# A recommendation tower: sample products in two parts of a tile, a ninth table looked up by one-hot products, and four id buffers

## The chip, the core and the metric

The kernel runs on one core of a Trainium2 chip. The metric is the device time of one execution in microseconds (us). An "engine" is one of the core's five queues of instructions: PE (TensorE, with its weight loads as PEld), DVE (VectorE), ACT (ScalarE), POOL (GpSimd) and SP (SyncE). They wait for each other by semaphores.

## What is computed

For 2048 samples there is a dense vector of 128 numbers and one row of 128 numbers from each of 26 tables, chosen by the sample's ids. The 27 vectors of a sample are multiplied with each other, the 351 products above the diagonal go with the dense vector through three layers (the dense vector enters twice).

```python
e = jnp.stack([tbl_0[ids[:, 0]], tbl_1[ids[:, 1]], ...], axis=1)
combined = jnp.concatenate((dense_features[:, None, :], sparse_features), axis=1)
interactions = jnp.einsum('bfd,bgd->bfg', combined, combined)
iu, ju = jnp.triu_indices(F + 1, k=1)
interactions_flat = interactions[:, iu, ju]
z = jnp.concatenate((dense_features, interactions_flat), axis=1)
...
h = jnp.concatenate([z, r_dense_features], axis=1)
h = jnp.maximum(h @ W_top1 + b_top1, 0.0)      # 607 -> 512
h = jnp.maximum(h @ W_top2 + b_top2, 0.0)      # 512 -> 256
y = h @ W_top3                                 # 256 -> 1
```

One table has 125,000 rows, eight have 12,500, ten 1,250 and seven 1,000.

## The kernel before

A **tile** is 128 samples (16 tiles), a **block** two tiles. The 27 vectors of a tile's samples stand in `feats`, 128 numbers down the partitions, one column for each slot of each sample, 32 columns a sample (27 slots and five of zeros). `feats` has room for four tiles.

A **lookup** serves the eight small tables (`SMALL`; seven of 1,000 rows, one of 1,250). VectorE compares the ids with row numbers to make one-hot matrices (`one_hot`, L444; eight or ten of 125x256). PE multiplies them with the table, which is held in two parts, `table_hi` and `table_lo` (`look_up`, L559): 16 matmuls, or 20 for the table of 1,250 rows. A lookup gives one table's rows of a whole block, and ACT empties it into `feats` (`empty_lookup`, L322). At the start each table is loaded, rounded by ACT (`round_table`, L314), and its second part is made by VectorE (`second_part`, L450).

A **gather** serves one of the eighteen other tables for one tile: an indirect DMA that POOL issues (L301), 128 rows. The eighteen gathers of a tile make five **chunks** of 4, 4, 4, 4 and 2. `rows` has room for six chunks, so POOL waits ahead of chunk q until PE has turned chunk q - 6. A **turn** (`turn_rows`, L570) is PE's transposing of a chunk, a matmul per table, into one of three banks called `side`, which lookups use too; ACT empties it (`empty_turn`, L329).

The **products** of a tile (`products`, L588) are taken for four samples at a time, a **group**: two matmuls of 64x54. In the trace each of these stands twice, as do the matmuls of the layers. A tile has four **parts** of eight groups. ACT reads a part (`read_products`, L346) from one of two buffers in four instructions, one for each sample of a group, into `diag`; VectorE brings the tile's products into rows of samples (`make_table`, L458 to L468) as `pairs`, PE turns these (`turn_pairs`, L599), and ACT copies them. The first layer (L607 with the pairs, L609 with the dense vector), the second (L618) and the third (L626) follow.

The order on PE is written out. With s counting the quarters of a tile t, in which four lookups of the next block also lie:

```python
for t in range(LAST):
    for s in range(SEGS):
        products(t, s)
        if s == 0 and t >= 2:
            third_layer(t - 2)
        for k in TURNS_AT[s]:          # chunks 0 | 1 | 2 | 3 and 4
            turn_rows(t + 1, k)
        look_up(...)                   # one lookup of the next block
        ...                            # s 1: turn_pairs, s 2: first_layer, s 3: second_layer
```

ACT's and VectorE's loops follow the same order. SP issues the loads, among them the ids of each lookup (`load_wanted`), seven lookups ahead in a ring of eight buffers.

Of the kernel before, what the change touches and what calls it, by code (L numbers as in the profile page):

```python
# [11 lines left out]
P = 128  # L12
# [10 lines left out]
SMALL = (10, 13, 17, 19, 21, 23, 24, 25)  # L23
SMALL_ROWS = (1000,) * 7 + (1250,)
LARGE = tuple(f for f in range(N_TABLES) if f not in SMALL)
# [4 lines left out]
NS, NG = len(SMALL), len(LARGE)  # L30
SLOTS = 1 + NS + NG
ORDER = (0,) + tuple(1 + f for f in SMALL) + tuple(1 + f for f in LARGE)
LOOKUPS = BLOCKS * NS
# [6 lines left out]
SEG_GROUPS = GROUPS // SEGS  # L40
BANK_GROUPS = 4
SEG_BANKS = SEG_GROUPS // BANK_GROUPS


W = P // GS
FT = P * W
# [27 lines left out]
WANTED = 8  # L74
# [3 lines left out]
def lookup_at(t, s):  # L78

    u = SEGS * (t % 2) + s  # L80
    return (t // 2 + 1) * NS + u if u < NS and t // 2 + 1 < BLOCKS else None
# [5 lines left out]
def side_order():  # L87

    sides = []
    for v in range(NS):  # L90
        sides.append(("look", v))
        if v in TURN_AFTER:
            sides.append(("turn", TURN_AFTER[v]))
    for t in range(LAST):
        for s in range(SEGS):
            sides += [("turn", NC * (t + 1) + k) for k in TURNS_AT[s]]
            if (v := lookup_at(t, s)) is not None:
                sides.append(("look", v))
    return {side: n for n, side in enumerate(sides)}
# [6 lines left out]
def arrivals(q):  # L106

    return sum(16 * CHUNK[i % NC][1] for i in range(q % SLOTS_OF_ROWS, q + 1, SLOTS_OF_ROWS))


def tower_program(nc, gather_ids, small_ids, dense_cols, dense_rows, small_tables, large_tables,
                  w_pairs, w_dense, w_dense2, w2, w3, b1, b2, y):
    ctx = ExitStack()
    with ctx:
# [12 lines left out]
        first_ids = sb("first_ids", [NS, BS], I32)  # L127
        first_ids_f = sb("first_ids_f", [NS, BS], F32R)
# [19 lines left out]

        side = [ctx.enter_context(nc.psum_tensor(f"side{i}", [P, BANK], F32)) for i in range(SIDES)]
        prod = [ctx.enter_context(nc.psum_tensor(f"prod{i}", [P, SEG_BANKS * BANK], F32)) for i in range(2)]  # L150
# [10 lines left out]
        raw_in = [sem(f"raw_in{i}") for i in range(NS)]  # L161
# [11 lines left out]
        hi_ready = [sem(f"hi_ready{i}") for i in range(NS)]  # L173
        lo_ready = [sem(f"lo_ready{i}") for i in range(NS)]
# [24 lines left out]
        def slots_of(t):  # L199
            return feats[:, t % FEAT_TILES * FT:(t % FEAT_TILES + 1) * FT].rearrange("d (b w) -> d w b", w=W)  # L200

        def raw_table(k):
            if CH[k] == MAX_CH:
# [10 lines left out]
        def tail_bank(n):  # L214
            return prod[n // SEG_BANKS][:, (n % SEG_BANKS) * BANK:(n % SEG_BANKS) * BANK + P]

# [13 lines left out]
        def _(sp):  # L230
            def load_wanted(v):
                if v >= WANTED:
                    sp.wait_ge(onehot_ready, v - WANTED + 1)
                sp.dma_start(wanted[v % WANTED][:, :],
                             small_ids[v // NS:v // NS + 1, v % NS, :].broadcast_to([P, BS]))\
# [16 lines left out]
            sp.dma_start(first_ids[:, :], small_ids[0]).then_inc(first_ids_in, 16)  # L252
            for k in range(NS):
# [8 lines left out]
            sp.dma_start(w1_sb[0:PR, 0:PC * H1].rearrange("p (c n) -> p c n", c=PC),  # L262
                         w_pairs.rearrange("c p n -> p c n")).then_inc(w_in, 16)
# [4 lines left out]
            sp.dma_start(b2_sb[:, :], b2).then_inc(w_in, 16)  # L268
            for t in range(TILES):
                for s in range(SEGS):  # L270
                    v = lookup_at(t, s)
                    if v is not None and v + WANTED - 1 < LOOKUPS:
                        load_wanted(v + WANTED - 1)
# [10 lines left out]
        def _(gp):  # L284
# [8 lines left out]
            for t in range(TILES):  # L293
                if t == 1:
                    gp.wait_ge(ids_rest_in, 16)
                for k, (g, m) in enumerate(CHUNK):
# [3 lines left out]
                    for f in range(m):  # L300
# [5 lines left out]
        def _(act):  # L306
            def copy_first_ids(v):
                act.wait_ge(first_ids_spread, v // 2 * 2 + 2)
                nc.scalar.activation(wanted[v][0:CP, :].bitcast(F32), spread_ids(v), ACT.Copy)\
# [6 lines left out]
            def empty_lookup(v):  # L316
                act.wait_ge(look_full, v + 1)
                if v == NS:
                    for k in range(NS):
                        act.wait_ge(lo_ready[k], 1)  # L320
                at = v // NS % 2 * JT * FT
                nc.scalar.activation(feats[:, at:at + JT * FT].rearrange("d (b w) -> d w b", w=W)[:, 1 + v % NS, :],  # L322
                                     look_bank(v)[:, 0:BS], ACT.Copy)\
                    .then_inc(side_read, 1)

            def empty_turn(t, k):
                q, (g, m) = NC * t + k, CHUNK[k]
                act.wait_ge(turn_full, q + 1)
                nc.scalar.activation(slots_of(t)[:, 1 + NS + g:1 + NS + g + m, :],  # L329
                                     turn_bank(q)[:, 0:m * P].rearrange("d (f b) -> d f b", f=m), ACT.Copy)\  # L330
                    .then_inc(side_read, 1)

            def place_dense(t):
                act.wait_ge(dense_in[t % DENSE], 16 * (t // DENSE + 1))
                nc.scalar.activation(slots_of(t)[:, 0, :].rearrange("d (n s) -> d n s", s=GS),
                                     dense[t % DENSE][:, :].rearrange("d (s n) -> d n s", s=GS), ACT.Copy)\
                    .then_inc(dense_placed, 1)

            def read_products(t, s):
                act.wait_ge(prod_full, SEGS * t + s + 1)  # L340
                if s == 0 and t >= 2:
                    act.wait_ge(table_made, t - 1)
                for i in range(GS):
                    part = slice(i * W, (i + 1) * W)
                    both = prod[s % 2][part, 0:SEG_GROUPS * HALF_COLS].rearrange("p (g r) -> p g r", g=SEG_GROUPS)
                    last = nc.scalar.activation(  # L346
                        diag[t % 2][part, s * SEG_GROUPS * SLOTS:(s + 1) * SEG_GROUPS * SLOTS]
                        .rearrange("p (g r) -> p g r", g=SEG_GROUPS),
                        both[:, :, i % HALVES * SLOTS:(i % HALVES + 1) * SLOTS], ACT.Copy)
# [43 lines left out]
            round_table(6)  # L393

            for t in range(LAST):
                for s in range(SEGS):
                    read_products(t, s)
# [7 lines left out]
                    if (v := lookup_at(t, s)) is not None:  # L405
# [4 lines left out]
            copy_result(LAST - 2)  # L410
# [337 lines left out]
```

## Time and profile before

| | |
|---|---|
| median of three runs | 497.05 us (496.47, 497.05, 499.03) |
| profiled execution | 496.88 us, of which the span of the trace 495.1 |
| granted TensorE clock, mean | 0.931 of full speed |
| busy: PE, POOL, DVE, ACT | 81%, 56%, 49%, 45% of the span |
| traffic from HBM | 33.41 MB, 68 GB/s over the span |

The span runs from the first to the last instruction that the profiler recorded. Times in the trace count from the span's start. A busy PE is not PE at its peak: its matmuls are pipelined, and an instruction's duration reaches beyond the start of the next, so intervals are better taken from start to start. "issue" as a releaser means that the profile shows nothing for which the engine waited.

### The profile page before, as it was taken

The numbers are of one execution on the slowest core, as the hardware profiler recorded it, in microseconds if no ns is written. First come the engines' busy times: TensorE is split into PE (matmuls) and PEld (weight loads), VectorE is DVE, ScalarE is ACT, GpSimd is POOL, SyncE is SP. The second block draws the span as 40 slices with busy tenths as digits, with TensorE's granted clock in tenths as the row PEclk, the third lists the DMA queues.
The fourth block names the chain that finished last, engine by engine and source line by source line (L and its number), as shares of the span: only waits on it lengthen the run. The fifth ranks groups of instructions, "written<-read, shape, count | busy, mean of one in ns | idle before, by whom it ended". The sixth has DMA issues, their size and how long they took to land.

```text
span 495.1 us, 10537 instructions
## 1 busy us (share of the span) xinstructions
PE 400.5 (81%) x4300; PEld 361.4 (73%) x4300; DVE 242.2 (49%) x682; ACT 222.4 (45%) x473; POOL 277.8 (56%) x296
## 2 busy tenths in 40 slices
PE   8619775878878977897888888789888879888998
PEld 7518664777767867786787778578776868778887
DVE  6228954427265272637437362744626364462242
ACT  3124444344525545353444435354543535454672
POOL 6755676556656655664665566566556656655000
PEclk9777898899998999899998989989897999979999
DMA  8922722222323231222312122232222211111000
GB/s 201 265 89 72 189 66 66 64 54 64 72 60 68 59 67 49 73 68 54 76 52 69 49 72 65 57 75 62 60 54 70 65 44 44 49 44 39 7 3 0
DMA packets 24603, 34.11 MB, mean 69 GB/s; under 512 B 8589, under 2 KB 18341, under 8 KB 24556
## 3 DMA queue, kind: packets, MB, share of 16 engines
q0 software_dynamic: 9216, 18.89, 14.9%
q1 hardware_dynamic: 13260, 14.41, 11.9%
q8 instruction: 34, 0.56, 0.5%
q10 hardware_dynamic: 2080, 0.15, 0.4%
q14 instruction: 13, 0.11, 0.1%
HBM read 33.41 MB, written 0.01 MB: 68 GB/s over the span
## 4 chain that ended last, share of the span: by engine, by line
PE 64%; issue 13%; another core or an unknown queue 11%; ACT 9%; DVE 2%; DMA 1%; SPq 0%; ACTq 0%; DVEq 0%
PE side L559 25%; PE prod L588 13%; PE mlp L607 8%; PE side L570 7%; PE mlp L618 5%; ACT diag L346 4%; ACT feats L329 3%; PE mlp L609 3%; PE mlp L626 2%; DMA feats<-in_tbl 1%; DVE onehot L444 1%; ACT feats L322 1%; PE mlp L599 1%; ACT table_hi L314 1%
## 5 line engine op out<-in xcount | busy, mean ns | idle before, releaser
L301 POOL DMA_INDIRECT rows<-in_tbl,ids x288 | 276.9, 961 | 179.3 <-PE side L570 70.6
L444 DVE TENSOR_SCALAR onehot<-wanted,row_no 125x256 fp32r<-125x256 int32 (+1 forms) x528 | 163.9, 381 | 85.8 <-PE side L559 38.3
L346 ACT ACTIVATE diag<-prod 32x216 f32<-32x216 f32 x256 | 87.6, 342 | 213.7 <-remote 156.0
L559 PE MATMUL side<-onehot,table_hi 125*128 125x256 f32 x496 | 142.6, 316 | 26.8 <-issue 12.0
L559 PE MATMUL side<-onehot,table_lo 125*128 125x256 f32 x496 | 137.5, 306 | 7.8 <-issue 7.1
L559 PEld LDWEIGHTS side<-onehot,table_hi 125*128 125x128 f32 x496 | 105.4, 213 | 30.3 <-issue 30.1
L559 PEld LDWEIGHTS side<-onehot,table_lo 125*128 125x128 f32 x496 | 105.7, 213 | 14.2 <-issue 13.8
L588 PE MATMUL prod<-feats 128*64 128x54 f32 x2048 | 84.0, 232 | 21.0 <-issue 16.2
L472 DVE TENSOR_SCALAR h<-mlp,b_sb 128x128 f32<-128x128 f32 x86 | 24.9, 345 | 151.6 <-remote 108.1
L588 PEld LDWEIGHTS prod<-feats 128*64 128x64 f32 x2048 | 72.4, 145 | 33.3 <-issue 21.9
L329 ACT ACTIVATE feats<-side 128x512 f32<-128x512 f32 (+1 forms) x80 | 76.8, 1002 | 1.2
L570 PE MATMUL side<-ident,rows 128*128 128x128 f32 x288 | 51.3, 296 | 16.2 <-issue 15.1
L322 ACT ACTIVATE feats<-side 128x256 f32<-128x256 f32 x64 | 41.0, 644 | 41.3 <-remote 24.7
L570 PEld LDWEIGHTS side<-ident,rows 128*128 128x128 f32 x288 | 32.9, 146 | 25.8 <-issue 22.3
L607 PE MATMUL mlp<-pairs_t,w_sb 117*128 117x128 f32 x360 | 50.3, 275 | 1.3 <-ACT pairs_t L354 0.9
L607 PEld LDWEIGHTS mlp<-pairs_t,w_sb 117*128 117x128 f32 x360 | 45.0, 191 | 2.6 <-issue 1.4
L458 DVE STREAM_TRANSPOSE table<-diag 128x864 f32<-128x864 f32 x16 | 30.7, 1918 | 4.7 <-ACT diag L346 4.7
L618 PE MATMUL mlp<-h,w_sb 128*128 128x128 f32 x240 | 29.2, 275 | 0.0
L618 PEld LDWEIGHTS mlp<-h,w_sb 128*128 128x128 f32 x240 | 28.1, 192 | 0.0
L609 PE MATMUL mlp<-dense,w_sb 128*128 128x128 f32 x120 | 23.2, 274 | 0.0
L554 PE MATMUL side<-onehot,feats 125*128 125x256 f32 x64 | 18.5, 454 | 5.0 <-issue 5.0
L626 PE MATMUL mlp<-h,w_sb 128*1 128x128 f32 x60 | 11.5, 270 | 12.3 <-issue 12.3
(51 smaller groups left out, 140.5 us busy)
## 6 DMA issues: line engine op xcount, KB each, us to landing
wanted<-in_small_ids SPq DMA_DIRECT2D x56, 128.0 KB
rows<-in_tbl,ids POOLq DMA_INDIRECT x288
feats<-in_tbl SPq DMA_DIRECT2D x7, 448.0 KB
dense<-in_dense_rows SPq DMA_DIRECT2D x16, 64.0 KB
w_sb<-in_w_pairs SPq DMA_DIRECT2D x1, 702.0 KB
table<-in_tbl SPq DMA_DIRECT2D x1, 560.0 KB
w_sb<-in_w SPq DMA_DIRECT2D x1, 512.0 KB
feats<-in_tbl SPq DMA_DIRECT2D x7, 52.0 KB
```

The costliest lines, as they stand in the source:

```text
L301: gp.indirect_dma_start(rows[:, q % SLOTS_OF_ROWS, f * D:(f + 1) * D], None, large_tables[g + f], bass.IndirectOffsetOnAxis(ap=ids[:, t, g ...
L322: nc.scalar.activation(feats[:, at:at + JT * FT].rearrange("d (b w) -> d w b", w=W)[:, 1 + v % NS, :], look_bank(v)[:, 0:BS], ACT.Copy)\
L329: nc.scalar.activation(slots_of(t)[:, 1 + NS + g:1 + NS + g + m, :], turn_bank(q)[:, 0:m * P].rearrange("d (f b) -> d f b", f=m), ACT.Copy)\
L346: last = nc.scalar.activation(diag[t % 2][part, s * SEG_GROUPS * SLOTS:(s + 1) * SEG_GROUPS * SLOTS] .rearrange("p (g r) -> p g r", g=SEG_ ...
L444: made = nc.vector.tensor_scalar(onehot[v % 2][:, c - row_nos_at(h), :], wants, row_no[:, c:c + 1], None, ALU.is_equal)
L458: nc.vector.transpose(by_row[:, :, 0:SLOTS].rearrange("p i j -> p j i"), diag[t % 2][:, :].rearrange("p (n j) -> p j n", j=SLOTS)).then_in ...
L559: last = nc.tensor.matmul(look_bank(v)[:, 0:BS], part_of(part, k)[:, c * D:(c + 1) * D], onehot[v % 2][:, c, :], start=(c == 0 and part is ...
L570: last = nc.tensor.transpose(turn_bank(q)[:, f * P:(f + 1) * P], rows[:, q % SLOTS_OF_ROWS, f * D:(f + 1) * D], ident[:, :])
L588: last = nc.tensor.matmul(prod[s % 2][h * HALF:(h + 1) * HALF, g * HALF_COLS:(g + 1) * HALF_COLS], half, half.rearrange("d (s w) -> d s w" ...
L607: nc.tensor.matmul(mlp[:, n * P:(n + 1) * P], w1_sb[0:PR, c * H1 + n * P:c * H1 + (n + 1) * P], pairs_t[:, c * P:(c + 1) * P], start=(c == ...
L609: last = nc.tensor.matmul(mlp[:, n * P:(n + 1) * P], w1_sb[:, PC * H1 + n * P:PC * H1 + (n + 1) * P], dense[t % DENSE][:, :], start=False, ...
L618: last = nc.tensor.matmul(mlp[:, n * P:(n + 1) * P], w2_sb[:, c * H2 + n * P:c * H2 + (n + 1) * P], h1[:, c * P:(c + 1) * P], start=(c == ...
```

## The change

A tile's products are taken in two parts of 16 groups, at s = 0 and s = 2, and ACT reads each in four instructions of twice the size. A ninth small table (number 22, 1,250 rows) is looked up in the six middle blocks: the lookup is the second at s = 0 of the odd tiles. For the tiles of these blocks the fifth chunk gathers one table, in the first and the last block two as before. The ids have four buffers in place of eight. In `feats` two samples now stand as a pair of 59 columns (27 slots, five zeros, 27 slots; `TWO`) in place of 64, which makes room. The ninth raw table is loaded into the place of the first layer's weights, so that SP's load of these waits for the table's second part. The third layer's weights are spread over 128 columns, its result standing 128 times. In the last tile the turn of the pairs of the tile before stands between the parts.

```diff
-SMALL = (10, 13, 17, 19, 21, 23, 24, 25)
+SMALL = (10, 13, 17, 19, 21, 23, 24, 25, 22)
+SMALL_ROWS = (1000,) * 7 + (1250,) * 2
+LARGE = tuple(f for f in range(N_TABLES) if f not in SMALL) + SMALL[-1:]
+NT, NG = len(SMALL), len(LARGE)
+NS = NT - 1
+LOOK_AT = ((0,), (1,), (2,), (3,), (4, NS), (5,), (6,), (7,))
+def tables_of(b):
+    return tuple(k for ks in LOOK_AT for k in ks if k < NS or 0 < b < BLOCKS - 1)
-BANK_GROUPS = 4
+PARTS = 2
+PART_SEGS = SEGS // PARTS
+PART_GROUPS = GROUPS // PARTS
+BANK_GROUPS = 8
-FT = P * W
+TWO = W + SLOTS
+FT = TWOS * TWO + 8
-WANTED = 8
+WANTED = 4
+def lookups_at(t, s):
+    b = t // JT + 1
+    return [LOOK_NO[b, k] for k in LOOK_AT[SEGS * (t % JT) + s] if (b, k) in LOOK_NO]
+def gathers_of(t, k):
+    return CHUNK[k][1] - (k == NC - 1 and 0 < t // JT < BLOCKS - 1)
...
+            sp.wait_ge(lo_ready[NS], 1)
             sp.dma_start(w1_sb[0:PR, 0:PC * H1].rearrange("p (c n) -> p c n", c=PC),
                          w_pairs.rearrange("c p n -> p c n")).then_inc(w_in, 16)
...
                 for i in range(GS):
                     part = slice(i * W, (i + 1) * W)
                     last = nc.scalar.activation(
-                        diag[t % 2][part, s * SEG_GROUPS * SLOTS:(s + 1) * SEG_GROUPS * SLOTS]
+                        diag[t % 2][part, r * PART_GROUPS * SLOTS:(r + 1) * PART_GROUPS * SLOTS]
...
-                for g in range(SEG_GROUPS):
+                for g in range(PART_GROUPS):
+                    to = (g // BANK_GROUPS) * BANK + (g % BANK_GROUPS) * HALF_COLS
                     for h in range(HALVES):
-                        at = t % FEAT_TILES * FT + (s * SEG_GROUPS + g) * P + h * HALF
+                        at = t % FEAT_TILES * FT + ((r * PART_GROUPS + g) * HALVES + h) * TWO
...
-                    last = nc.tensor.matmul(mlp[0:1, 0:P], w3_sb[:, c:c + 1], h2[:, c * P:(c + 1) * P],
+                    last = nc.tensor.matmul(mlp[:, 0:P], w3_sb[:, c:c + 1].broadcast_to([P, P]), h2[:, c * P:(c + 1) * P],
...
-                    products(t, s)
+                    if s % PART_SEGS == 0:
+                        products(t, s // PART_SEGS)
...
-                    if (v := lookup_at(t, s)) is not None:
+                    for v in lookups_at(t, s):
                         look_up(v)
...
             third_layer(LAST - 2)
+            turn_pairs(LAST - 1)
             products(LAST, 1)
-            turn_pairs(LAST - 1)
-            products(LAST, 2)
-            products(LAST, 3)
```

How it moves the rows on PE, first before the change, from the first layer of a tile (s = 2) over s = 3 to the turn of the next tile's chunk 0:

```order
L609 MATMUL mlp<-dense,w_sb 128x128
L588 MATMUL prod<-feats 64x54 x16
L570 MATMUL side<-ident,rows 128x128 x6
L559 MATMUL side<-onehot,table_hi 128x256
...
L618 MATMUL mlp<-h,w_sb 128x128 x8
L588 MATMUL prod<-feats 64x54 x16
L626 MATMUL mlp<-h,w_sb 1x128 x2
L570 MATMUL side<-ident,rows 128x128 x4
```

And the same stretch of PE after the change:

```order
L664 MATMUL mlp<-dense,w_sb 128x128
L625 MATMUL side<-ident,rows 128x128 x5
L614 MATMUL side<-onehot,table_hi 128x256
...
L673 MATMUL mlp<-h,w_sb 128x128 x8
L644 MATMUL prod<-feats 64x54 x32
L681 MATMUL mlp<-h,w_sb 128x128 x2
L625 MATMUL side<-ident,rows 128x128 x4
```

The products no longer stand ahead of the turns of chunks 3 and 4 (five matmuls in place of six), nor ahead of chunk 1; those of s = 3 and s = 1 stand behind those of s = 2 and s = 0.

On ACT, a tile before the change, from the emptying of chunk 0 at s = 0 to the read at s = 3:

```order
L329 ACTIVATE feats<-side 128x4x128
L322 ACTIVATE feats<-side 128x256
L346 ACTIVATE diag<-prod 32x216 x4
L329 ACTIVATE feats<-side 128x4x128
L335 ACTIVATE feats<-dense 128x128
L322 ACTIVATE feats<-side 128x256
L354 ACTIVATE pairs_t<-mlp 117x384
L346 ACTIVATE diag<-prod 32x216 x4
L329 ACTIVATE feats<-side 128x4x128
L322 ACTIVATE feats<-side 128x256
L346 ACTIVATE diag<-prod 32x216 x4
```

And after it, in an odd tile of a middle block (L368 empties a lookup, L375 a turn, L393 reads products):

```order
L375 ACTIVATE feats<-side 128x4x64x2
L368 ACTIVATE feats<-side 128x2x64x2 x2
L375 ACTIVATE feats<-side 128x4x64x2
L383 ACTIVATE feats<-dense 128x64x2
L368 ACTIVATE feats<-side 128x2x64x2
L402 ACTIVATE pairs_t<-mlp 117x384
L393 ACTIVATE diag<-prod 32x432 x4
L375 ACTIVATE feats<-side 128x4x64x2
L368 ACTIVATE feats<-side 128x2x64x2
L375 ACTIVATE feats<-side 128x4x64x2
```

The ninth lookup is emptied behind the fifth (x2), the reads at s = 1 and s = 3 are gone, and each that is left is of 32x432. POOL's gathers are 276 in place of 288.

## Rows read from the trace of the kernel before

**Rows 1.** The page's first part: engine, busy us, share of the span, instructions.

```profile
PE 400.5 (81%) x4300; PEld 361.4 (73%) x4300; DVE 242.2 (49%) x682; ACT 222.4 (45%) x473; POOL 277.8 (56%) x296
```

**Rows 2.** The chain of waits: start, duration (us), what.

```profile
225.21 2.39 PE side L559 x20
227.60 1.79 PE mlp L618 x16
...
426.95 1.92 PE side L559 x16
...
455.63 2.40 PE side L559 x20
```

**Rows 3.** POOL's timeline: start, duration, instruction, idle time ahead and its releaser.

```profile
205.95 0.95 POOL L301 DMA_INDIRECT rows<-in_tbl,ids  x1 [1.92 <-PE side L570]
...
209.70 0.95 POOL L301 DMA_INDIRECT rows<-in_tbl,ids  x1 [0.30 <-issue]
212.15 0.95 POOL L301 DMA_INDIRECT rows<-in_tbl,ids  x1 [1.50 <-PE side L570]
...
218.35 0.95 POOL L301 DMA_INDIRECT rows<-in_tbl,ids  x1 [1.42 <-remote]
...
225.26 1.05 POOL L301 DMA_INDIRECT rows<-in_tbl,ids  x1 [2.21 <-PE side L570]
...
231.66 0.94 POOL L301 DMA_INDIRECT rows<-in_tbl,ids  x1 [0.30 <-issue]
```

**Rows 4.** PE's timeline, s = 2 to the next s = 0.

```profile
213.15 1.14 PE L588 MATMUL prod<-feats 128*64 128x54 f32 x32
214.22 0.66 PE L570 MATMUL side<-ident,rows 128*128 128x128 f32 x4
214.63 0.36 PE L559 MATMUL side<-onehot,table_hi 125*128 125x256 f32 x1
...
217.93 0.38 PE L559 MATMUL side<-onehot,table_hi 125*128 125x256 f32 x1 [0.43 <-issue]
...
218.27 0.83 PE L607 MATMUL mlp<-pairs_t,w_sb 117*128 117x128 f32 x6
...
221.93 1.03 PE L588 MATMUL prod<-feats 128*64 128x54 f32 x27
...
233.91 1.01 PE L570 MATMUL side<-ident,rows 128*128 128x128 f32 x4 [1.05 <-issue]
```

**Rows 5.** ACT's timeline, around 210 us and near the end.

```profile
208.74 0.62 ACT L322 ACTIVATE feats<-side 128x256 f32<-128x256 f32 x1 [0.50 <-PE side L559]
...
218.05 1.40 ACT L346 ACTIVATE diag<-prod 32x216 f32<-32x216 f32 x4 [2.61 <-remote]
...
460.93 1.40 ACT L346 ACTIVATE diag<-prod 32x216 f32<-32x216 f32 x4 [2.25 <-PE prod L588]
```

**Rows 6.** PE's timeline near the end.

```profile
459.74 1.14 PE L588 MATMUL prod<-feats 128*64 128x54 f32 x32
460.81 0.60 PE L626 MATMUL mlp<-h,w_sb 128*1 128x128 f32 x4
```

**Rows 7.** Four stretches: length, busy us (instructions) by engine, granted clock, DMA.

```profile
201.00:206.00 5.00, 2.73 (x29) 1.71 (x26) 4.93 (x11) 0.39 (x2) 2.47 (x4) 0.99 0.28 74
206.00:209.30 3.30, 3.30 (x25) 3.08 (x26) 1.26 (x4) 2.75 (x6) 2.69 (x3) 0.50 0.17 49
212.15:215.80 3.65, 3.65 (x55) 3.45 (x54) 2.80 (x10) 3.23 (x8) 2.92 (x3) 1.00 0.29 76
225.26:230.40 5.14, 5.14 (x68) 4.96 (x67) 3.15 (x11) 2.82 (x5) 3.92 (x5) 1.00 0.36 66
```

**Rows 8.** VectorE's timeline, one row.

```profile
208.82 2.47 DVE L444 TENSOR_SCALAR onehot<-wanted,row_no 125x256 fp32r<-125x256 int32 x8 [1.98 <-PE side L559]
```

**Rows 9.** Groups of instructions: shape, count, busy us, mean ns.

```profile
L450 DVE TENSOR_TENSOR table_lo<-table,table_hi 125x1280 fp32r<-125x1280 f32 x1 | 1.5, 1477 | 0.0
...
L314 ACT ACTIVATE table_hi<-table 125x1280 fp32r<-125x1280 f32 x1 | 1.3, 1287 | 0.0
```

More of the change, by code:

```diff
@@ L96, in side_order @@
             sides += [("turn", NC * (t + 1) + k) for k in TURNS_AT[s]]
-            if (v := lookup_at(t, s)) is not None:
-                sides.append(("look", v))
+            sides += [("look", v) for v in lookups_at(t, s)]
     return {side: n for n, side in enumerate(sides)}
@@ L106, in arrivals @@
 def arrivals(q):
-    return sum(16 * CHUNK[i % NC][1] for i in range(q % SLOTS_OF_ROWS, q + 1, SLOTS_OF_ROWS))
+    return sum(16 * gathers_of(i // NC, i % NC) for i in range(q % SLOTS_OF_ROWS, q + 1, SLOTS_OF_ROWS))
 def tower_program(nc, gather_ids, small_ids, dense_cols, dense_rows, small_tables, large_tables,
@@ L160, in tower_program @@
         first_wanted_ready = sem("first_wanted_ready")
-        raw_in = [sem(f"raw_in{i}") for i in range(NS)]
+        raw_in = [sem(f"raw_in{i}") for i in range(NT)]
         dense_in = [sem(f"dense_in{i}") for i in range(DENSE)]
@@ L299, in _ @@
                         gp.wait_ge(turn_full, q - SLOTS_OF_ROWS + 1)
-                    for f in range(m):
+                    for f in range(gathers_of(t, k)):
                         gp.indirect_dma_start(rows[:, q % SLOTS_OF_ROWS, f * D:(f + 1) * D], None, large_tables[g + f],
@@ L404, in _ @@
                             place_dense(t + 1)
-                    if (v := lookup_at(t, s)) is not None:
+                    for v in lookups_at(t, s):
                         empty_lookup(v)
@@ L505, in _ @@
             second_part(6)
+            second_part(NS)
             for k in range(NS):
@@ L509, in _ @@
             for i in range(2, FEAT_TILES):
-                nc.vector.memset(slots_of(i)[:, SLOTS:W, :], 0.0).then_inc(pads_ready, 1)
+                clear_pads(i)
             for t in range(TILES):
                 for s in range(SEGS):
-                    v = lookup_at(t, s)
-                    if v is not None and NS < v < LOOKUPS - 1:
-                        one_hot(v + 1)
+                    for v in lookups_at(t, s):
+                        if NS < v < LOOKUPS - 1:
+                            one_hot(v + 1)
                     if s == 0 and t >= 1:
@@ L655, in _ @@
                             turn_rows(t + 1, k)
-                    if (v := lookup_at(t, s)) is not None:
+                    for v in lookups_at(t, s):
                         look_up(v)
```

151 lines of the change are left out of this document (82 added, 69 removed).

## The prediction

> **What bounds the kernel now.** I read the page first: PE is busy 81% of the span and no other engine is above 56% [rows 1], which looks like a kernel bound by TensorE. The chain of waits gives the beat: from the lookup with twenty matmuls at 225.21 to the one at 455.63 eight tiles pass, so a tile takes 28.8 us. The pieces of a tile are in the same view and in PE's timeline: a lookup of 16 matmuls 1.92 us, one of 20 2.39, a part of the products 1.07 (213.15 to 214.22), four turns 0.41 (214.22 to 214.63), the first layer 3.66 (218.27 to 221.93), the second 1.79, the third layer at most 0.60 [rows 2, 4, 6]. Four parts, 18 turns, four lookups and the layers make 4.3 + 1.9 + 7.9 + 6.0, with the three pair turns 0.4 (an estimate from the turns): 20.5 us of work at the full clock in 28.8. So something else sets the beat, and PE waits inside runs of plain matmuls, with "issue" as the releaser [rows 4].
>
> POOL's timeline shows what. I call gathers that follow each other at 1.25 us a train. POOL waits for PE's turns at four places of a tile, so there are four trains: four gathers from 205.95, four from 212.15, four from 218.35 and six from 225.26 [rows 3]. A train of four lasts 4.7 us (209.70 + 0.95 - 205.95), one of six 7.34. After each POOL is idle for 1.4 to 2.2 us, although the turns it waits for are long done: at s = 2 they ran at 214.22 and POOL's train ended at about 216.9 (212.15 + 4.7), yet it went on only at 218.35. The products from 213.15 were likewise read by ACT only at 218.05 [rows 5]. The end of PE's stall at 217.93 [rows 4] is 1.0 us after the end of the train, and ACT's and POOL's starts follow it. After the train of six it is 1.3 us (232.60 to 233.91).
>
> So while a train runs, PE's completions are held back from some point on, and PE itself stops. When? From the start of a train to the first stall PE began 55 matmuls in one train of four (212.15 to 215.80) and 68 in the train of six (225.26 to 230.40) [rows 7]. Early in a train an update still comes at once: a lookup that ended 2.8 us into the train from 205.95 was emptied at 208.74, half a microsecond after ACT fell idle [rows 5]. And once the gathers are over, near the end, a part of the products that starts at 459.74 is read at 460.93 with no delay [rows 5, 6]. I take this as the working rule: **about 55 to 68 matmuls per train; what comes after them, and its updates, waits until about 1.0 to 1.3 us after the train.** Why the chip does so no row tells.
>
> **The change, part by part.** *The ninth lookup.* In the odd tiles of the twelve middle ones a lookup of twenty matmuls is added: +2.4 us of PE (the row at 225.21); a turn less per tile is -0.1 each. That is +2.2 us per block of two tiles, on an engine with 8 us per tile to spare. VectorE makes ten more one-hots, 3.1 us (ten eighths of 2.47 [rows 8]); at 49% busy [rows 1] it has the room. ACT empties one more bank, 0.6 us (the row at 208.74), and is idle 2.61 ahead of the read at 218.05 [rows 5]. *The gather.* Tiles 2 to 13 gather 17 tables instead of 18, so the last train has five in place of six: -1.25 us of POOL per tile.
>
> *The parts.* This moves most. The sequence between turns is now: turn 0, lookup, turn 1, lookup, pair turns, 64 product matmuls (as the trace counts, two for each in the program), turn 2, lookup, first layer, turns 3 and 4, lookup, second layer, 64 product matmuls, third layer, turn 0. I walk one tile by the working rule, counting from the start of the train that turn 0 frees.
>
> (a) Turn 0 to turn 2. In an even tile turn 1 stands 2.3 us behind turn 0, only some 16 matmuls into the train, so by the rule its update comes at once and POOL goes on without a pause: eight gathers, 7 x 1.25 + 0.95 = 9.7 us. PE reaches its products after 12 + 4 + 16 + 3 = 35 matmuls, at 4.6 us, does 20 to 33 of the 64 and stops at about 5.3. It is released at 9.7 + 1.3 = 11.0. In the stalled window from 201 to 206 PE still began a few matmuls now and then [rows 7], so some 30 are left: 0.5 us at full clock and 1.0 at half, with turn 2 (0.4 or 0.8) and POOL's start 0.3 later: 12.2 to 13.1, I take 12.8. In an odd tile the two lookups stand between turns 0 and 1 (36 matmuls, 4.4 us); turn 1 comes when the train ends and I take the old 6.2, then 4.7 + 1.0 + the rest of the products and turn 2, 0.7 to 1.0: 6.7, in sum 12.9. Before: 12.4 (205.95 to 218.35).
>
> (b) Turn 2 to turns 3 and 4: lookup, first layer and six turns, 1.92 + 3.66 + 0.6 = 6.2, and 16 + 32 matmuls stay under the limit. No part of the products stands before the turns now. Before: 6.9 (218.35 to 225.26).
>
> (c) Turn 4 to turn 0: a train of five, 4 x 1.25 + 0.95 = 5.95, release 1.2 later, then the 26 to 35 product matmuls that are left 0.5, the third layer 0.5, the turns 0.4 and POOL's start 0.3: 8.9, taken as 9.0. Before: 28.8 - 12.4 - 6.9 = 9.5 on average.
>
> Sum 12.85 + 6.2 + 9.0 = 28.1 in place of 28.8, **-0.7 us in each of twelve tiles, -8.4**. Two tiles still issue eighteen gathers: -0.7 + 1.25 each, +1.1.
>
> *ACT's reads.* Eight of 32x432 in place of sixteen of 32x216 (four take 1.40 at 460.93, 0.35 each [rows 5]). Of 32x432 there is no row; below it is 0.35, above 0.70, twice. I take 0.55, nearer the upper end: by that ACT frees some 1 us per tile, but a part is read only when all its 64 matmuls are done. In the steady tiles that is behind the release; price nothing. If that cover were gone, a read of 2.2 us ahead of the emptied bank for the second lookup would cost 1 us a tile. The new step of 59 in feats is not in any row either: between no change and 0.6 us per tile (ACT's emptyings 10% longer), I take none. *The third layer* at 128 columns: its matmuls have the same 128 moving columns; the weight load is longer and runs ahead. Nothing.
>
> *The start.* The rounding and second part of one more table of ten chunks, 1.29 us on ACT and 1.48 on VectorE [rows 9], and one more table to load. Between 0 and 2.8; I take 1.5. The four id buffers still load three lookups ahead, at a lookup every 7 us; nothing. If a load came late, the one-hots wait and PE behind them. w_pairs now waits on SP for the ninth table's second part, with id loads queued behind it; it is first needed by the first layer of tile 0, a tile's time later. *The end.* Tile 14 has no gathers and hangs on ACT's reads: four of 1.40 become two of 2.2, -1.0.
>
> In sum -8.4 + 1.1 + 1.5 - 1.0 = -6.8. The profiled execution took 496.9 us, the median of the three runs is 497.05, the same for this purpose: **490 us**, with 482 to 496 as this forecast's own range.
>
> A rule that speaks against the change: VectorE in a two-port mode holds a port that GpSimd needs to write a gather's descriptors, so a gather then waits for the whole VectorE instruction (the Trainium skill, SBUF — State Buffer, "SBUF: two separate sides"). By that rule sixty more one-hots could hold POOL up. The rows speak against it: the gather at 209.70 took 0.95 us in the middle of eight one-hots from 208.82 to 211.29 [rows 3, 8], the same as the one at 205.95 before them; the longest, at 225.26, took 1.05.
>
> **The rivals.** *The long train starves PE* (slower). With eight gathers in a row PE stands still for 5 to 6 us. Behind the stall of 201 to 206 the granted clock was 0.50 from 206.0 to 209.3, the lower of its two levels, 1.2 GHz [rows 7]. That fell on a lookup that nothing waited for; now it would fall on the rest of the products, turn 2 and the lookup behind it: (a) 13.3 and (b) 7.6 in even tiles, 30.0 in sum, and some 28.6 in odd ones. That is +0.5 x 12, with start and the two long tiles 505. It decides if (a) exceeds 13.2 us. *The trains dissolve* (much faster): PE gets its products and turn 2 done within the long train, since the limit grows with the train (68 matmuls in the six, 55 in the four). Then (a) is 9.7 + 1.0 + 0.5 = 11.2 and (b) and (c) 15.1: 26.3, and 12 x 2.5 less, with 1.6 for start, long tiles and end 468 us. *Nothing moves*: turn 1's update is held back in even tiles too, PE's lookups take up the saved gather; 497. *PE is the bound after all*: +2.2 x 6 + 1.6, 512; 20.5 us of work in 28.8 speak against it. *VectorE holds the gathers up*: one wait of the length of the new one-hots per block, 6 x 3.1, 515.
>
> **How the numbers follow.** Forecast 0.33; dissolving trains 0.14; starving 0.27; nothing moves 0.15; PE-bound 0.08; held gathers 0.03. A measurement here tells about 0.5% from no change, 2.5 us. The forecast's range lies nearly all on the faster side: faster 0.14 + 0.31 + 0.02 = 0.47; slower 0.24 + 0.08 + 0.03 = 0.35; same the rest, 0.18. 478 leaves out most of the dissolving trains, 508 the last two rivals: two in ten.
>
> **What would show it.** In POOL's timeline trains of 8, 4 and 5 in even tiles and of 4, 4, 4 and 5 in odd ones, with 12.8, 6.2 and 9.0 us from start to start. PE stalls inside the products, not inside lookups. Two reads of 2.2 us per tile on ACT. Wrong: trains of four with 6.2 in even tiles (turn 1 held back); turn 2 within the long train; a low clock on the lookup after turn 2; gathers longer than 1.05 us.

## The result: 533.48 us, slower by 7.4%

The changed kernel takes 533.48 us (median of ten, 530.67 to 535.03), the one before beside it 496.65; the ratio is 1.074 (1.071 to 1.076). The forecast of 490 and its range were wrong, and so was the sign. The medians of the kernel before differ between the sets of runs below (496, 487 and 489 us), so kernels are compared by their ratio to it. A ratio leaves out the executions that ran visibly slower than the others of the same kernel; the medians of e7, e8 and e10 include a few of them.

The first part of the page after, as [rows 1]:

```profile
PE 421.6 (79%) x4408; PEld 396.0 (75%) x4408; DVE 257.4 (48%) x747; ACT 212.3 (40%) x352; POOL 265.2 (50%) x284
```

POOL issues twelve gathers less and is busy 12.6 us less, in a span that is 36.1 us longer: it waits more. Its timeline over a block after, as [rows 3], the gathers within a train left out:

```profile
185.50 0.94 POOL L348 DMA_INDIRECT rows<-in_tbl,ids  x1 [3.72 <-PE side L625]
...
194.25 0.94 POOL L348 DMA_INDIRECT rows<-in_tbl,ids  x1 [0.30 <-issue]
200.27 0.94 POOL L348 DMA_INDIRECT rows<-in_tbl,ids  x1 [5.07 <-PE side L625]
...
207.09 0.94 POOL L348 DMA_INDIRECT rows<-in_tbl,ids  x1 [2.14 <-PE side L625]
...
217.34 0.94 POOL L348 DMA_INDIRECT rows<-in_tbl,ids  x1 [4.25 <-PE side L625]
...
223.41 0.94 POOL L348 DMA_INDIRECT rows<-in_tbl,ids  x1 [1.39 <-PE side L625]
...
231.72 0.94 POOL L348 DMA_INDIRECT rows<-in_tbl,ids  x1 [3.62 <-PE side L625]
...
238.22 0.94 POOL L348 DMA_INDIRECT rows<-in_tbl,ids  x1 [1.81 <-PE side L625]
...
248.86 0.94 POOL L348 DMA_INDIRECT rows<-in_tbl,ids  x1 [4.70 <-PE side L625]
```

The trains are those of the forecast: 8, 4 and 5 gathers in the even tile, 4, 4, 4 and 5 in the odd one. Their intervals are not (the two tiles of this block; all steady tiles together make 31.2 on average):

| stretch | before | forecast | even tile | odd tile |
|---|---|---|---|---|
| (a) turn 0 to turn 2 | 12.4 | 12.8, 12.9 | 14.77 | 14.38 |
| (b) turn 2 to turns 3 and 4 | 6.9 | 6.2 | 6.82 | 6.50 |
| (c) turn 4 to turn 0 | 9.5 | 9.0 | 10.25 | 10.64 |
| tile | 28.8 | 28.1 | 31.84 | 31.52 |

What stands in the waits of 5.07 and 4.25 us is in PE's timeline after (as [rows 4]; first ahead of turn 2, then ahead of turn 0):

```profile
190.16 0.91 PE L644 MATMUL prod<-feats 128*64 128x54 f32 x22
...
192.64 0.33 PE L644 MATMUL prod<-feats 128*64 128x54 f32 x4 [1.13 <-issue]
194.11 0.28 PE L644 MATMUL prod<-feats 128*64 128x54 f32 x2 [1.15 <-issue]
...
196.97 1.98 PE L644 MATMUL prod<-feats 128*64 128x54 f32 x32 [0.48 <-issue]
198.88 1.12 PE L625 MATMUL side<-ident,rows 128*128 128x128 f32 x4
...
214.23 1.09 PE L644 MATMUL prod<-feats 128*64 128x54 f32 x30 [1.09 <-issue]
215.25 0.95 PE L681 MATMUL mlp<-h,w_sb 128*128 128x128 f32 x4
216.00 1.06 PE L625 MATMUL side<-ident,rows 128*128 128x128 f32 x4
```

PE comes to its 64 products inside the train, is stopped within them, and does the last 30 or 32 when the train is over; the turn that POOL waits for stands behind them. After the train of eight (end at 195.19) that is 1.78 us of release, 1.9 of products, 1.1 of turns, 0.3 until POOL starts: the 5.07. Windows of the same stretches, as [rows 7] (length, busy us and instructions of PE, PEld, DVE, ACT and POOL, granted clock, share and GB/s of DMA):

```profile
185.50:191.30 5.80, 5.45 (x62) 4.97 (x60) 4.09 (x11) 3.80 (x7) 4.57 (x5) 1.00 0.39 71
191.30:196.97 5.67, 1.07 (x11) 0.99 (x10) 2.55 (x8) 1.13 (x2) 2.98 (x4) 0.84 0.29 74
196.97:200.27 3.30, 3.30 (x39) 3.20 (x39) 0.00 (x0) 1.26 (x3) 0.00 (x1) 0.50 0.09 30
213.03:217.34 4.31, 3.22 (x43) 3.17 (x42) 1.74 (x7) 1.95 (x4) 0.06 (x2) 0.80 0.23 59
```

62 matmuls, then 11 in 5.67 us, and then the leftover at 0.50, the lower level, 1.2 GHz, with POOL idle. In the last window the clock falls only behind the products: it is 1.00 over the 30 of them and 0.59 over the third layer and the turns. ACT's read, 2.12 us at 198.98, lies beside turn 2 and POOL's wait ends with the turn, not with the read:

```profile
198.98 2.12 ACT L393 ACTIVATE diag<-prod 32x432 f32<-32x432 f32 x4 [3.64 <-PE prod L644]
```

All of it is lost in the steady tiles. Gather 37, the first of tile 2, starts at 57.4 us (57.8 before), the last ends at 492.4 (457.9), and 38.8 us follow it (37.2).

### The profile page after: what moved, and what is told of

The parts are those of the page before. It is cut to its first block, busy times and chain, and to the rows that moved or that the text cites. A ratio compares the mean times of both kernels' runs of the same rounds, so it can differ in the third digit from the quotient of the medians.

```text
span 531.2 us, 10706 instructions
## 1 busy us (share of the span) xinstructions
PE 421.6 (79%) x4408; PEld 396.0 (75%) x4408; DVE 257.4 (48%) x747; ACT 212.3 (40%) x352; POOL 265.2 (50%) x284
## 4 chain that ended last, share of the span: by engine, by line
PE 70%; issue 17%; ACT 6%; another core or an unknown queue 3%; DVE 3%; POOL 0%; ACTq 0%; POOLq 0%; DVEq 0%
PE side L614 25%; PE prod L644 18%; PE mlp L662 7%; PE side L625 6%; PE mlp L673 5%; ACT diag L393 3%; PE mlp L664 2%; DVE onehot L492 2%; ACT feats L375 2%; PE side L609 2%; PE mlp L654 1%; PE mlp L681 1%; PE side L688 1%; DVE table L506 1%
## 5 line engine op out<-in xcount | busy, mean ns | idle before, releaser
L348 POOL DMA_INDIRECT rows<-in_tbl,ids x276 | 264.4, 958 | 226.4 <-PE side L625 151.6
L614 PE MATMUL side<-onehot,table_hi 125*128 125x256 f32 x556 | 157.2, 315 | 14.9 <-DVE table_lo L498 12.3
L644 PE MATMUL prod<-feats 128*64 128x54 f32 x2048 | 100.8, 241 | 78.9 <-issue 75.6
L644 PEld LDWEIGHTS prod<-feats 128*64 128x64 f32 x2048 | 85.8, 154 | 93.3 <-issue 86.4
L614 PE MATMUL side<-onehot,table_lo 125*128 125x256 f32 x556 | 149.8, 302 | 0.0
L614 PEld LDWEIGHTS side<-onehot,table_hi 125*128 125x128 f32 x556 | 119.5, 215 | 17.6 <-issue 16.9
L393 ACT ACTIVATE diag<-prod 32x432 f32<-32x432 f32 x128 | 66.8, 521 | 148.5 <-PE prod L644 147.4
L614 PEld LDWEIGHTS side<-onehot,table_lo 125*128 125x128 f32 x556 | 118.6, 213 | 0.0
L375 ACT ACTIVATE feats<-side 128x512 f32<-128x512 f32 (+2 forms) x80 | 78.8, 1033 | 44.8 <-PE side L625 44.4
L368 ACT ACTIVATE feats<-side 128x256 f32<-128x256 f32 x70 | 46.0, 660 | 99.2 <-remote 56.1
L673 PEld LDWEIGHTS mlp<-h,w_sb 128*128 128x128 f32 x240 | 28.1, 192 | 0.8 <-DVE h L520 0.8
L609 PEld LDWEIGHTS side<-onehot,feats 125*128 125x128 f32 x64 | 14.8, 238 | 6.8 <-issue 4.2
```

Source lines behind the costliest of these rows:

```text
L348: gp.indirect_dma_start(rows[:, q % SLOTS_OF_ROWS, f * D:(f + 1) * D], None, large_tables[g + f], bass.IndirectOffsetOnAxis(ap=ids[:, t, g ...
L368: nc.scalar.activation(slot_of_pair(v), look_bank(v)[:, 0:BS].rearrange("d (j b x) -> d j b x", j=JT, x=2), ACT.Copy)\
L375: nc.scalar.activation(slots_of(t, 1 + NS + g, m), turn_bank(q)[:, 0:m * P].rearrange("d (f b x) -> d f b x", f=m, x=2), ACT.Copy)\
L393: last = nc.scalar.activation(diag[t % 2][part, r * PART_GROUPS * SLOTS:(r + 1) * PART_GROUPS * SLOTS] .rearrange("p (k g x) -> p k g x", ...
L609: last = nc.tensor.matmul(look_bank(v)[:, 0:BS], raw_table(k)[:, c * D:(c + 1) * D], onehot[v % 2][:, c, :].bitcast(F32), start=(c == 0), ...
L614: last = nc.tensor.matmul(look_bank(v)[:, 0:BS], part_of(part, k)[:, c * D:(c + 1) * D], onehot[v % 2][:, c, :], start=(c == 0 and part is ...
```

## The experiments

**Which part costs.** e1: two parts alone, in the kernel before.

```diff
-SEG_GROUPS = GROUPS // SEGS
-BANK_GROUPS = 4
+PARTS = 2
+PART_GROUPS = GROUPS // PARTS
+BANK_GROUPS = 8
...
-                    products(t, s)
+                    if s % PART_SEGS == 0:
+                        products(t, s // PART_SEGS)
```

> The kernel before with the two parts of 16 groups alone (old layout of feats, eight small tables, eight id buffers, narrow third layer). Theory A: the 64 product matmuls that now stand in one run ahead of a turn reach the point where a train of gathers holds PE back, 20 to 30 of them are left over, and the turn that POOL waits for comes 2 to 3.5 us later behind each such run. Then this kernel alone is slower by most of the measured difference: 515 to 532 us, with POOL idle 4 to 5 us after the trains that end at a run of products (ahead of turns 0 and 2). Rival B, the ninth lookup (20 more matmuls, ten more one-hots) is what costs: 495 to 500 us. Rival C, the four reads of twice the size on ACT cost: also slower than before, but then POOL's waits end at the end of a read and not at the end of the product matmuls.

Measured: 568.91 us, 1.147 (1.144 to 1.150), slower than the whole change and well above the 515 to 532 expected. e2: the whole change with four parts again.

```diff
-PARTS = 2
+PARTS = 4
-BANK_GROUPS = 8
+BANK_GROUPS = 4
```

> The changed kernel with the products in four parts of eight groups again; the ninth table, four id buffers, pairs at 59 columns and the wide third layer stay. Theory A: the loss goes with the parts, so 485 to 500 us, and a gather less per tile may show as a gain of up to 1.25 us a tile. Rival B (ninth lookup) and a rival D (the layout of feats, the wide third layer, four id buffers): 525 to 533 us.

Measured: 487.72 us, 0.982 (0.978 to 0.986). So the ninth table, the layout of 59, four id buffers and the wide third layer together gain 1.8%, and two parts lose it: rivals B and D fall. Two parts without the ninth table are worse than with it. POOL's timeline of e1 shows why (one tile and the start of the next, the gathers within a train left out):

```profile
129.99 0.94 POOL L303 DMA_INDIRECT rows<-in_tbl,ids  x1 [5.60 <-PE side L571]
...
144.76 0.94 POOL L303 DMA_INDIRECT rows<-in_tbl,ids  x1 [5.10 <-PE side L571]
...
151.01 0.94 POOL L303 DMA_INDIRECT rows<-in_tbl,ids  x1 [1.56 <-PE side L571]
...
163.63 0.94 POOL L303 DMA_INDIRECT rows<-in_tbl,ids  x1 [5.44 <-PE side L571]
```

Every tile has three trains (8, 4 and 6); this one takes 33.64 us, and the mean is 34.0. In the changed kernel the ninth lookup stands between turns 0 and 1 of the odd tiles, where it parts the train of eight.

**Is it the order of products and turn?** e3 puts the turns of each quarter ahead of its products, on PE and ACT, e4 does so in the kernel before.

```diff
-                    if s % PART_SEGS == 0:
-                        products(t, s // PART_SEGS)
-                    if s == 0 and t >= 2:
-                        third_layer(t - 2)
                     if t + 1 < TILES:
                         for k in TURNS_AT[s]:
                             turn_rows(t + 1, k)
+                    if s % PART_SEGS == 0:
+                        products(t, s // PART_SEGS)
+                    if s == 0 and t >= 2:
+                        third_layer(t - 2)
```

> The changed kernel with the turns of each quarter put ahead of its products on PE, and ACT's emptying of the turn ahead of its read. Theory A: after a train POOL waits only for the release and the turn itself, 1.5 to 2.5 us instead of 3.6 to 5.1, at two places of each tile; 470 to 500 us. Rivals B, C and D: the amount of work on each engine is the same, so 525 to 535 us. If the whole of PE's held-back work only moves to another place, it stays above 515.

> The kernel before with the turns of each quarter ahead of its products, on PE and ACT. Theory A: before, only the turn of s = 0 (2.6 us after the train) stood behind held-back products and the third layer; putting it ahead saves up to 1 us a tile, 482 to 492 us. If the order of turn and products doesn't matter: 495 to 498.

Measured: e3 624.40 us, 1.263 (1.256 to 1.269); e4 506.31, 1.022 (1.019 to 1.024). Theory A as I had put it falls: work that a turn does not stand behind is not free. In e3 turns 1 and 2 both come early, so that the trains are 8, 5 and 4, and POOL waits 10.80 us after the eight:

```profile
143.74 0.95 POOL L348 DMA_INDIRECT rows<-in_tbl,ids  x1 [4.82 <-PE side L625]
...
164.25 0.95 POOL L348 DMA_INDIRECT rows<-in_tbl,ids  x1 [10.80 <-PE side L625]
```

What is left over then is a lookup and the first layer, whose matmuls are longer than products.

The theory that I form instead: **PE does some 50 to 59 matmuls in a train on average, however long the train; the rest of a tile's 267 or 276 is done while POOL is idle.** Counted over eight tiles of each trace (a train ends where POOL pauses more than 0.7 us; matmuls that begin in trains, divided by the number of trains):

| kernel | us a tile | trains a tile | matmuls in a train | POOL idle a tile, us |
|---|---|---|---|---|
| before | 28.7 | 4.0 | 59 | 7.3 |
| e2, four parts | 28.4 | 4.0 | 56 | 8.1 |
| changed | 31.2 | 3.5 | 50 | 11.0 |
| e1, two parts alone | 34.0 | 3.0 | 56 | 12.4 |
| e3, turns first | 37.6 | 3.0 | 55 | 17.0 |

These are means over unlike trains. In the same five traces a train of four holds 29 to 64 matmuls, one of five 61 to 72, of six 64 to 70 and of eight 62 to 75. The low counts are not held back: from 200.27 on, for one, PE runs through a lookup and the first layer without a stall, and 34 matmuls are what fits into 4.7 us. What the traces show is a limit of some 55 to 75 that four more gathers hardly move.

**Do the gathers hold PE back at all?** e7 and e11 replace each gather by a plain load of 128 consecutive rows, in the changed kernel and in the one before; the output is computed from rows that the ids do not ask for.

```diff
-                        gp.indirect_dma_start(rows[...], None, large_tables[g + f],
-                                              bass.IndirectOffsetOnAxis(ap=ids[:, t, g + f:g + f + 1], axis=0))
+                        gp.dma_start(rows[...], large_tables[g + f][t % 4 * P:(t % 4 + 1) * P, :])
```

> The changed kernel with each indirect gather replaced by a plain load of 128 consecutive rows of the same table, issued by POOL at the same place (the rows of the gathered tables are others than the ids ask for; all counts, sizes and waits stay). If the indirect gathers hold PE back: no stalls of PE with the releaser issue over 0.4 us, updates at once, and a tile of 21 to 25 us, 380 to 450 us in all. If PE is held back by something else (its code, the arrival of rows, any transfer that POOL issues): the stalls stay, 520 to 535.

> The kernel before with plain loads of 128 consecutive rows in place of the indirect gathers (rows of the gathered tables are others than the ids ask for), beside the changed kernel with the same, 380.7 us. If the two parts cost only through the gathers' holding PE back, this kernel takes about as long or a little less, 365 to 385 us (by PE it has 1.1 us of lookup less per tile). If two parts in place of four cost something by themselves (reads, a buffer held longer), the changed kernel would stand further off: this one 340 to 360.

Measured: e7 380.69 us, 0.767 (0.761 to 0.774); e11 361.76, 0.743 (0.741 to 0.745), between its two ranges. The page's first part for e7, and a window of 200 us:

```profile
PE 359.1 (96%) x4408; PEld 345.5 (92%) x4408; DVE 239.8 (64%) x747; ACT 211.0 (56%) x352; POOL 156.8 (42%) x284
```

```profile
100.00:300.00 200.00, 197.01 (x2500) 191.86 (x2499) 133.04 (x428) 111.20 (x186) 85.80 (x154) 1.00 0.31 82
```

And the queue of POOL's transfers (packets, MB, share of 16 engines), in the changed kernel and in e7:

```profile
q0 software_dynamic: 8832, 18.11, 13.6%
```

```profile
q0 software_dynamic: 8832, 18.11, 17.0%
```

PE is busy nearly all the time at the full clock, though as many packets and bytes go through the same queue. So packets and bytes as such don't hold PE back; indirect gathers do. That the scattered rows hold it back by arriving late is spoken against by the packet records of the changed kernel's trace: a gather's first packet starts 1.65 us after the gather (median), the first of a train and the eighth alike, and the last packet 1.25 to 1.28 us after the end of a train of 4, 5 or 8, while PE's release moves from 1.0 to 1.8 us. That leaves what POOL does to issue an indirect gather; which part of it is not shown.

Without indirect gathers 64 products in a row cost nothing of the kind. The changed kernel is then 18.9 us behind by the medians, which come from two sets of runs (e7's lie between 376.57 and 382.43), and 14.8 by the spans of the traces (374.7 and 359.9). In the steady tiles the gap is 2.06 us a block (23.57 + 20.45 against 21.22 + 20.74), 12.4 in six blocks. Six ninth lookups at 2.2 us net, an estimate, would be 13, since PE is now the bound. So two parts by themselves cost next to nothing in the steady tiles.

**Does a break in the train help?** e9 puts four memsets of a scratch tile (1.62 us) behind the second chunk of each tile, in the middle of the train of eight.

```diff
+                    if k == 1:
+                        for _ in range(4):
+                            rest()      # memset of 128x256, each waiting for the last
```

> The changed kernel with a pause of POOL of some 1.3 us (four memsets of 128x256) behind the second chunk of each tile, which is between the two halves of the train of eight. If the length of an unbroken train costs (PE does some 60 matmuls in it, however long it is), the release in the pause lets the products and the turn of s = 2 be done within the second half: 2 to 2.6 us less in each even tile, nothing in odd tiles where POOL waits there anyway, 512 to 522 us. If the number of gathers between two turns counts and not the break, the pause is added: 533 to 542 us.

Measured: 502.57 us, 1.035 (1.030 to 1.040): 0.039 less than the changed kernel, some 19 us. (The 512 to 522 were meant beside a kernel before of 497; by the ratio it is 514.) POOL's timeline over an even tile, the gathers within a train left out:

```profile
179.19 0.94 POOL L358 DMA_INDIRECT rows<-in_tbl,ids  x1 [3.53 <-PE side L638]
...
183.88 1.62 POOL L339 MEMSET idle_sb<- 128x256 f32 x4
185.66 1.07 POOL L358 DMA_INDIRECT rows<-in_tbl,ids  x1 [0.16 <-issue]
...
194.54 0.94 POOL L358 DMA_INDIRECT rows<-in_tbl,ids  x1 [0.30 <-issue]
197.49 0.94 POOL L358 DMA_INDIRECT rows<-in_tbl,ids  x1 [2.01 <-remote]
```

Behind the pause eight gathers follow each other: the turn that POOL waits 5.07 us for in the changed kernel is done in time. By the traces even tiles fall from 31.7 to 28.0 us on average and odd ones from 30.5 to 29.9, of which some 0.6 each is the difference between the two sets of runs. A pause that does nothing useful makes the kernel faster.

**Is it the spacing?** e10, e12: a memset of 128x128 or 128x256 behind each gather of the changed kernel; e14, e16: of 128x256 or 128x384 with four parts; e15: of 128x256 in the kernel before.

```diff
                             .then_inc(gathered[q % SLOTS_OF_ROWS], 16)
+                        rest()
```

> The changed kernel with a small memset of a scratch tile (128x128) on POOL behind each gather, so that gathers of a train start about 1.45 to 1.6 us apart in place of 1.25. The release after a train came 1.0, 1.2, 1.3 and 1.75 us after its end for 4, 5, 6 and 8 gathers, as if each gather left 0.19 us of work undone. Backlog theory: at 1.45 us and more there is no backlog, PE is not held back, and a tile takes 17 spaced gathers and a little, 25 to 27.5 us: 440 to 485 us. Rival, PE is held back after some 60 matmuls of any train, whatever its spacing: trains only become longer by 0.2 to 0.35 us for each gather, 570 to 610 us.

> The changed kernel with a larger memset (128x256) behind each gather, about 1.5 us from gather to gather. With 128x128 the spacing was 1.34 to 1.49, the release after a train of eight came 0.9 us after it in place of 1.75, after one of five 0.7 in place of 1.2, and the time fell from 533 to 523. Backlog theory: each gather takes 1.43 us of something that PE needs too; at 1.5 it keeps up, stalls of PE go, and a tile takes 17 x 1.5 and little more: 440 to 480 us. If PE is held in any train: 525 to 560 us.

> The changed kernel with four equal parts, the fastest so far (487.7 us), with the same larger memset behind each gather. Backlog theory: 440 to 475 us, faster than both. If PE is held in any train: trains last 0.25 us longer for each gather, 17 x 0.25 x 13 = 55, so 510 to 545 us.

> The kernel before with the memset of 128x256 behind each gather, so that the spacing is tried without anything of the change. If a train at 1.45 to 1.5 us holds PE back much less: 0.96 to 0.98 of the kernel before (18 gathers of 1.48 are 26.6 us, and 0.5 of idle, for 28.8). If the gain with four parts came from the ninth table or the layout: 1.0 or more.

> Four equal parts and the rest of the change, with a memset of 128x384 behind each gather, 1.6 us from gather to gather. With 1.45 to 1.5 PE still stalled 0.2 to 0.4 us at a time within long trains. If at 1.6 nothing is held back, POOL is the bound with 17 x 1.6 = 27.2 us a tile, and PE has no stalls over 0.3 us: 0.96 to 0.99 of the kernel before. If a part of the hold-back stays whatever the spacing, the stalls are as many as at 1.5, and the time is 1.0 or more.

Measured: e10 522.97 us, 1.050 (1.041 to 1.059); e12 480.33, 0.984 (0.978 to 0.989); **e14 468.63, 0.961 (0.959 to 0.964)**, faster than both kernels; e15 483.81, 0.991 (0.987 to 0.995); e16 481.96, 0.987 (0.983 to 0.991). e10 (expected 440 to 485, or 570 to 610) and e15 (0.96 to 0.98, or 1.0) fit neither of their theories, e12 lies at the edge of the one and e14 within it. With 1.44 to 1.6 us from gather to gather a long train starves PE much less: in e14 POOL goes on for 17 gathers and more while PE works. PE's stalls of over 0.15 us that end with "issue", between 150 and 350 us, sum to 33 us in the kernel before and in the changed one alike (what the change adds stands behind the stalls: more work left over, at a lower clock), 26 in e2, 14 in e14, 3 in e16 and none in e7 and e11. POOL's group of gathers (count, busy us, mean ns, idle time ahead and its releasers) in the changed kernel, in e14 and in e16:

```profile
L348 POOL DMA_INDIRECT rows<-in_tbl,ids x276 | 264.4, 958 | 226.4 <-PE side L625 151.6 <-issue 68.3 <-remote 5.3
```

```profile
L358 POOL DMA_INDIRECT rows<-in_tbl,ids x276 | 278.8, 1010 | 56.9 <-issue 40.6 <-PE side L638 10.1 <-remote 5.1
```

```profile
L358 POOL DMA_INDIRECT rows<-in_tbl,ids x276 | 282.8, 1025 | 46.1 <-issue 44.8 <-DMA ids<-in_gather_ids 1.1 <-PE side L638 0.2
```

The wait for PE's turns goes from 151.6 us to 10.1 and 0.2. In e16 POOL is the bound: 17 gathers of 1.54 to 1.70 us, 27.7 us a tile, which is why it is slower than e14 (26.5).

```profile
257.67 0.95 POOL L358 DMA_INDIRECT rows<-in_tbl,ids  x1 [0.16 <-issue]
258.61 0.44 POOL L339 MEMSET idle_sb<- 128x384 f32 x1
259.21 0.95 POOL L358 DMA_INDIRECT rows<-in_tbl,ids  x1 [0.16 <-issue]
```

**Smaller suspects.** e5: VectorE makes the table ahead of the one-hots at s = 0. e6: a narrow third layer. e8: four parts of 6, 10, 12 and 4 groups.

```diff
-                    for v in lookups_at(t, s):
-                        if NS < v < LOOKUPS - 1:
-                            one_hot(v + 1)
                     if s == 0 and t >= 1:
                         make_table(t - 1)
...
+                    for v in lookups_at(t, s):
+                        if NS < v < LOOKUPS - 1:
+                            one_hot(v + 1)
```

```diff
-                    last = nc.tensor.matmul(mlp[:, 0:P], w3_sb[:, c:c + 1].broadcast_to([P, P]), ...
+                    last = nc.tensor.matmul(mlp[0:1, 0:P], w3_sb[:, c:c + 1], ...
```

```diff
-PARTS = 2
-PART_GROUPS = GROUPS // PARTS
+PARTS = 4
+PART_GROUPS = (6, 10, 12, 4)
```

> The changed kernel with VectorE's order at s = 0 turned round: the table of the tile before (L506 to L516) ahead of the one-hots of the two next lookups. In the changed kernel's odd tiles the one-hots of the sixth lookup, which wait for the fifth, stand ahead of that table, and PE waits 0.6 us for its pairs ahead of 64 product matmuls. If this wait counts: 0.6 to 1.2 us in each of six odd tiles, 524 to 530 us. If the leftover of product matmuls behind the train sets the time: the same within 0.5%, 530 to 536.

> The changed kernel with the third layer's weights one column wide again. It stands among the work left over ahead of turn 0 in each tile (four matmuls, 0.75 to 1.15 us there). If the width of 128 costs: 0.2 to 0.5 us in each tile, 526 to 531 us. If only the number of matmuls counts: the same within 0.5% as the changed kernel, 1.07 of the kernel before.

> The changed kernel with four parts of 6, 10, 12 and 4 groups in place of two of 16 (ninth table and the rest as changed). If a train of gathers allows PE some 60 matmuls, whatever they are, the four stretches between turns should hold about equally many: now 56 to 66 (76 in odd tiles) where parts of eight groups have 48 to 80. Then PE has little left over after each train: faster than with four equal parts (487.7), 465 to 484 us. If time and not the count sets the limit, or the order of the parts doesn't matter: 485 to 492.

Measured: e5 540.32 us, 1.086 (1.077 to 1.095): no gain, rather a loss, outside both ranges; its trace has 3.25 trains a tile in place of 3.5, trains of eight in odd tiles too, which fits the new theory but was not tried by itself. e6 525.89, 1.079 (1.074 to 1.084): as the changed kernel, the width costs nothing that shows. e8 503.12, 1.013 (1.009 to 1.016), slower than four equal parts and than both its ranges: equal counts of matmuls are not the best division. The first layer's stretch takes PE's time and not its count; more I can't say.

## Why the prediction was wrong

*The rule and the trains* were right: trains that hold PE back after some 60 matmuls (62 measured), the eight gathers in even tiles, the ninth lookup that parts them in odd ones.

*The step that failed* is the price of the work left over behind a train, first of all of the products: "some 30 are left: 0.5 us at full clock and 1.0 at half" in (a), and "the 26 to 35 product matmuls that are left 0.5" in (c). A part of 32, as the trace counts, takes 1.07 [rows 4], so 30 are 1.0 at the full clock and 2.0 at half. Measured: 1.9 at half in (a) of the even tile, 1.22 for 20 in the odd one, 1.02 in (c) at the full clock. With the slip mended my own sum is 12.7 to 14.1 in (a) and 9.4 to 10.4 in (c), 28.3 to 30.7 a tile; all but its lower end is slower than before. The measured 31.2 lies above even that, so the slip is not the whole. Against the upper ends of my own terms (13.1, 6.2 and 9.0) the even tile is some 3.5 us too long: 1.4 for the products, 1.2 for turns and third layer, 0.6 in (b), 0.4 for the release.

*Next to it:* the clock, which I had as an either-or in (a) and left out in (c). It was 0.50 and 0.55 over the products of (a), 1.00 and 0.91 over those of (c), and 0.50 to 0.59 over the turns, and the third layer in (c), behind them. In (c) these took 1.8 together in place of 0.9 (2.1 in the odd tile). The price of four turns, 0.4, was also counted to the start of the next matmul, while POOL waits for their end, 0.66 at the full clock [rows 4]; the row at 233.91 had them at 1.01. The release after the train of eight was 1.78, not 1.3. (b) was 6.5 to 6.8, not 6.2.

*The rival that came true* is the long train that starves PE, in its place and kind, with 14.77 in (a) beyond its 13.2; its 505 carried the same slip, and its low clock on the lookup made (b) 6.8 and not 7.6. I gave it 0.27 and the forecast 0.33.

*The ninth table* was not tried alone: with four parts it and the rest of the change give 0.982. In the plain kernels it costs PE about what I had taken (12.4 against 13). That it also parts a train is worth more than it costs: the odd tiles, which hold it, take 30.5 us on average and the even ones 31.7. *ACT's reads* were 0.53 each (0.55 taken), hidden as said. *VectorE* did not hold the gathers in the steady tiles: their mean is 958 ns with sixty more one-hots, 961 before. By the Trainium skill (SBUF — State Buffer, "SBUF: two separate sides") a gather would wait for a VectorE instruction in a two-port mode. No run here shows which instructions are in that mode. At the start, though, four gathers that began beside the second part of a table on VectorE (L498, 1.2 to 1.5 us) took 1.29 to 1.96 us, four before the change likewise, while eight others that overlapped one took 0.95 or little more. *Start and end:* 0.4 us less and 1.6 more, where I had 1.5 more and 1.0 less.

## What to carry to other kernels

Where POOL gathers by indirect DMA back to back, look at how much another engine gets done in a run of gathers, and count runs, not only work: a change that joins two runs takes away a period in which PE could work. Price what is left over behind a stall at the clock that the engine has there, and from the row of the same count. A short pause between gathers can gain time (from 0.982 to 0.961 with four parts, from 1 to 0.991 in the kernel before), which no view of busy time suggests.

## What was unexpected

- With gathers 1.25 us apart PE did up to 64 matmuls in a train of four gathers and only 62 to 82 in one of eight (82 in e5). At 1.44 to 1.6 us single trains of 17 and 18 gathers in e12, e14 and e15 held 234 to 278, nearly all of a tile's work, and at 1.54 to 1.70 (e16) POOL no longer waited for PE (0.2 us in the run).
- The release came later the longer the train: 1.0 us after four gathers [rows 4], 1.2 after five, 1.3 after six, 1.8 after eight (means), as if each gather left some 0.19 us of work undone. What the two share, and why PE's updates wait with it, is open. The Trainium skill (DMA: Bandwidth & Descriptors, "SWDGE vs HWDGE vs iDMA") has direct and indirect transfers from GpSimd on one path, in which GpSimd writes descriptors into rings in SBUF. That alone doesn't explain it, since the plain loads of e7 held nothing back.
- A gather took 0.95 us or 1.07 in e16, each beside the same memsets. Of the 144 that took over 1.04 us 142 overlapped a one-hot on VectorE, of the 131 under 1.00 us 45 did. Nothing was changed to try this, and without memsets (the kernel before) most gathers beside one-hots took 0.95.
